# Scores of a mixture of attention heads: keys and a 94-wide band of relative positions, rows ordered by query

## The chip, the cores and the metric

One core of one Trainium2 chip runs the whole program. The metric is the device time of one execution in microseconds (us). Engines are named as in the profile: PE (TensorE), with its weight loads as PEld, DVE (VectorE), ACT (ScalarE), POOL (GpSimd) and SP (SyncE, which here only issues transfers).

## The reference, cut to what matters

The model turns 64 images into 49 tokens each, joins 32 text tokens (81 tokens of width 256 a sequence), runs one causal attention, then a mixture of attention heads (`_moa`: 8 experts, two of them gated on for a token), then a mixture of 16 feed-forward experts. The change lies in `_moa`, here with 81 positions, head width 128 and a table of 129 relative positions:

```python
gates = _topk_gates(x @ gate_w, 2)
q = (einsum('bsd,edh->bseh', x, q_w) + q_b) * HD ** -0.5
k = x @ k_w + k_b
v = x @ v_w + v_b
scores = einsum('bqeh,bkh->beqk', q, k)
rel_s = einsum('bqeh,rh->beqr', q, rel_table)
rel_idx = clip(pos[None, :] - pos[:, None], -64, 64) + 64
scores = scores + take_along_axis(rel_s, rel_idx[None, None], axis=-1)
p = softmax(scores, axis=-1)
ctx = einsum('beqk,bkh->bqeh', p, v)
out = einsum('bqeh,ehd,bqe->bqd', ctx, o_w, gates)
```

So a row (query, expert) needs 81 scores with keys, and, for key k, its product with the table's row for k minus q. A query needs 81 neighbouring offsets of the 161 that occur (-80 to 80); which 81 they are shifts by one from a query to the next.

## The kernel before, in words

Sixteen groups of four sequences (NB = 4, GT = 324 tokens) go through one loop body; the first and the last group have bodies of their own. Each engine has its own program, and semaphores join them. The order of work is written out by hand: the feed-forward experts of the *previous* group are cut into 32 units ("up" and "down" halves of 16 experts, `UNITS`), and `fill(n)` on PE, ACT, DVE and SP puts the next n of them between the dependent steps of the present group. A unit is six matmuls of 324 columns on PE. `FILL_S2` counts the units ahead of the loop over the four sequences in the stage described next.

The stage of the mixture ("s2" in the code) runs so for a group:

- PE makes the queries of the 8 experts (L718), ACT adds the bias and writes them to `qeT`, 324 columns an expert (L983), in the order expert, then token.
- A sequence has 648 rows (8 experts x 81 queries), taken as six tiles of 108 rows, which therefore cut across experts. PE multiplies each tile by `krel` (L734): the 81 keys and all 161 offsets, 242 columns. Two tiles fill a PSUM bank. ACT (L991, banks 0 and 2 of a sequence's three) and DVE (L1370, bank 1) copy them to `sr`.
- The 81 offsets of a row start at a place that depends on its query. No engine shifts a row by its own amount, so the 161 offset products go to DRAM (`rel_scratch`, L423) and come back skewed (L410, `rel_back`): the source steps one element less than a row's length from row to row. As a tile cuts across experts, this takes six transfers a sequence (`PIECES`), of 81, 27, 54, 54, 27 and 81 rows for each of two tiles.
- SP issues these in order: out 0; gates out; out 1, back 0; gates in; out 2, back 1; out 3, back 2; back 3; then the feed-forward gates that the next units need (`load_gate`, L374).
- The gates of the mixture travel too: PE transposes them (L764), ACT copies them (L1018), L428 writes them to DRAM, L434 reads them back as 24 rows of 108.
- Sequence 0's softmax begins on DVE (L1398 add, L1399 maximum, L1400 subtract); the sequences 1 to 3 use POOL for the add (L1114, `s2_sum`) and the subtraction (L1119, `s2_less_max`), with the maximum on DVE between them (L1375, `s2_top`). ACT takes exp (L999, `s2_soft`), DVE the sum (L1380, `s2_total`) and the factor with the gates (L1385 to L1389, `s2_factor`).
- PE transposes the probabilities (L745), ACT copies them (L1004, `p2_out`), PE multiplies by the values (L754), ACT writes `ctxT` (L1009, `ctx_out`).

While the four sequences' scores are copied out, PE runs the next group's patch embedding (L472). Each engine takes its work in program order: ACT reaches `p2_out(b)` only after `s2_soft(b+1)`, and DVE reaches `s2_total(2)` only after the feed-forward step (L1262, L1230) that stands ahead of it.

Of the kernel before, what the change touches and what calls it, by code (L numbers as in the profile page):

```python
# [18 lines left out]
F32 = mybir.dt.float32  # L19
F32R = mybir.dt.float32r  # L20
BF16 = mybir.dt.bfloat16
ALU = mybir.AluOpType
# [4 lines left out]
T = NPATCH + NTEXT  # L27
# [4 lines left out]
NB = 4  # L32
# [12 lines left out]
KW = T + RW  # L45
EF, FH = 16, 128
PT = 108
NP = HC * T // PT
# [5 lines left out]
FILL_LN, FILL_S2 = 7, 4  # L54


PIECES = [(e, q, (e * T + q) // PT, (e * T + q) % PT, min(T - q, PT - (e * T + q) % PT))
          for e in range(EA // 2) for q in range(T) if q == 0 or (e * T + q) % PT == 0]
# [15 lines left out]
def build(nc, A, out):  # L74
    ctx = ExitStack()
    with ctx:
# [59 lines left out]
        scores_room = sb("scores_room", [PT, NB * NP * T])  # L136
        s1 = scores_room[:].rearrange("p (s c i t) -> p s c i t", s=2, c=DC, i=NP)
# [9 lines left out]
        krel = sb("krel", [128, NB, KW])  # L147
# [7 lines left out]
        sr = sr_q8[0:PT]  # L155
# [7 lines left out]
        gate_pairs = sb("gate_pairs", [PT, NB, NP])  # L163
        s2max = sb("s2max", [PT, NB, NP])
        s1max = s2max[:].rearrange("p (s c) i -> p s c i", s=2)
        s2fac = sb("s2fac", [PT, NB, NP])
        p2T = p1T[:, 0:EA * T]
# [15 lines left out]
        gate_rows = ctxT[0:NB * NP].rearrange("p e t -> p (e t)")[:, EA * GT - PT:EA * GT]  # L183
# [30 lines left out]
        rel_dram = nc.dram_tensor("rel_scratch", [NB, EA * T, RW], F32, kind="Internal")  # L214
        gate2_dram = nc.dram_tensor("gate2_scratch", [EF, GT], F32, kind="Internal")
        gate_dram = nc.dram_tensor("gate_scratch", [NB, EA, T], F32, kind="Internal")
# [22 lines left out]
        relb_in = [signal(f"relb_in{b}", 16 * len(PIECES)) for b in range(NB)]  # L239
        gates_out = signal("gates_out", 16)  # L240
        gates_in = signal("gates_in", 16)
# [107 lines left out]
        def _(sp):  # L349
# [27 lines left out]
            def body(g, do_b, do_next):  # L377
# [38 lines left out]
                fill(1 + FILL_LN + 1)  # L416
                sp.wait_ge(qe_ps.sem, qe_ps.at(g, EA))
                sp.dma_start(turns[:, :], A["moa_ow"]).then_inc(moa_ow_in.sem, 16)
                for b in range(NB):
# [3 lines left out]
                    sp.dma_start(rel_dram.ap()[b].rearrange("(i p) r -> p i r", p=PT),  # L423
# [1113 lines left out]
```

## Time and profile before

| | us |
|---|---|
| median of 3 runs (lowest, highest) | 2001.57 (2001.4, 2004.1) |
| the profiled execution | 2007.51 |
| its span, first to last instruction | 2005.7 |
| PE busy in it | 1869.5 (93%) |
| DVE, ACT, POOL busy | 1175.1, 779.7, 344.0 |

Busy time of PE counts matmuls that overlap in the pipeline, so it says that PE seldom stands still, and not how near it is to its peak. The rows of the timeline give a start, a length, engine, line, output and inputs, the number of instructions merged, and in brackets the engine's idle time before it and what ended it.

### The profile page before, as it was taken

What the parts mean: (1) busy time and instruction counts of PE and PEld (TensorE: products, weight loads), DVE (VectorE), ACT (ScalarE), POOL (GpSimd) and SP (SyncE); (2) the same over time, 40 slices, a digit from 0 to 9 for tenths busy, and PEclk for the clock granted to TensorE, in tenths of its full rate; (3) what the DMA queues carried; (4) which work ended last, traced back from release to release, by engine and by line L of the source; (5) the groups of instructions that cost most, each with busy time, mean ns of one, the idle gap of its engine ahead of it and who ended that gap; (6) DMA issues with size and microseconds to landing.
All of it is one profiled execution on the core that took longest, in us unless ns stands there. A gap on an engine that the chain in (4) does not pass through costs nothing.

```text
span 2005.7 us, 40625 instructions
## 1 busy us (share of the span) xinstructions
PE 1869.5 (93%) x15072; PEld 1542.9 (77%) x15072; DVE 1175.1 (59%) x3027; ACT 779.7 (39%) x1697; POOL 344.0 (17%) x342
## 2 busy tenths in 40 slices
PE   6688999999999999999999999999999999999987
PEld 5566878778787877878788787887878787787867
DVE  3637566475656747565574646647565674756544
ACT  2234343344433344344344333434433344434322
POOL 1112021121202112121121202112120211212110
PEclk8579999999999999999999999999999999999988
DMA  3321312323131222312223131232313123230222
GB/s 102 94 72 48 104 32 71 82 80 92 48 95 45 74 82 76 91 44 79 62 80 84 49 102 37 74 82 80 92 46 93 49 74 82 76 95 29 78 51 60
DMA packets 154126, 144.74 MB, mean 72 GB/s; under 512 B 70753, under 2 KB 141802, under 8 KB 149866
## 3 DMA queue, kind: packets, MB, share of 16 engines
q1 hardware_dynamic: 152042, 136.84, 25.2%
q10 hardware_dynamic: 1920, 5.31, 0.8%
q8 instruction: 152, 2.49, 0.5%
q14 instruction: 12, 0.10, 0.0%
HBM read 109.60 MB, written 32.51 MB: 71 GB/s over the span
## 4 chain that ended last, share of the span: by engine, by line
PE 53%; issue 21%; DVE 11%; DMA 4%; POOL 4%; ACT 3%; SPq 2%; DVEq 0%; POOLq 0%; ACTq 0%
PE pa L718 7%; PE pa L734 6%; PE pa L619 4%; PE pa L632 3%; PE pa L519 3%; PE pa L678 2%; PE pa L645 2%; PE p_up L543 2%; SPq L410 2%; PE pa L472 2%; PE pa L507 2%; PE p_acc L557 2%; DMA rel_scratch<-sr 2%; PE p_up L544 2%; PE p_up L545 2%
## 5 line engine op out<-in xcount | busy, mean ns | idle before, releaser
L906 ACT ACTIVATE hid_hi<-gated 128x324 fp32r<-128x324 f32 x256 | 120.3, 470 | 214.9 <-PE p_acc L560 136.3
L557 PE MATMUL p_acc<-hid_hi,w_hi 128*128 128x324 f32 x512 | 193.2, 377 | 4.5 <-DVE hid_lo L1230 3.5
L1104 POOL TENSOR_TENSOR scores_room<-scores_room,s2max 108x486 f32<-108x486 f32 x128 | 128.3, 1002 | 328.9 <-DVE s2max L1319 328.9
L1230 DVE SCALAR_TENSOR_TENSOR hid_lo<-gated,hid_hi 128x324 fp32r<-128x324 f32 x256 | 174.2, 680 | 14.8 <-ACT hid_hi L906 14.8
L793 PE MATMUL pa<-turns,ctxT 128*108 128x256 f32 x768 | 175.2, 381 | 0.5 <-ACT ctxT L1009 0.5
L543 PE MATMUL p_up<-xn_hi,w_hi 128*128 128x324 f32 x512 | 174.4, 341 | 0.0
L1262 DVE SCALAR_TENSOR_TENSOR gated<-p_up,ff_b,gate 128x324 f32<-128x324 f32 x256 | 140.7, 550 | 53.2 <-PE p_up L545 38.8
L734 PE MATMUL pa<-krel,qeT 128*108 128x242 f32 x768 | 163.5, 369 | 0.0
L1370 DVE COPY sr<-pa 108x484 f32<-108x484 f32 x64 | 42.3, 661 | 206.4 <-PE pa L734 206.4
L544 PE MATMUL p_up<-xn_hi,w_lo 128*128 128x324 f32 x512 | 161.4, 315 | 0.0
L545 PE MATMUL p_up<-xn_lo,w_hi 128*128 128x324 f32 x512 | 160.3, 313 | 0.0
L559 PE MATMUL p_acc<-hid_hi,w_lo 128*128 128x324 f32 x512 | 160.0, 312 | 0.0
L560 PE MATMUL p_acc<-hid_lo,w_hi 128*128 128x324 f32 x512 | 159.7, 312 | 0.0
L793 PEld LDWEIGHTS pa<-turns,ctxT 128*108 128x108 f32 x768 | 130.4, 173 | 35.7 <-issue 5.9
L1114 POOL TENSOR_TENSOR sr<-sr,scores_room 108x486 f32<-108x486 f32 x48 | 60.3, 1255 | 558.2 <-DMA scores_room<-rel_scratch 558.0
L1088 POOL TENSOR_TENSOR rstd<-vareps,neg_half 108x3 f32<-108x3 f32 (+1 forms) x48 | 48.5, 1011 | 609.5 <-DVE vareps L1175 405.7
L734 PEld LDWEIGHTS pa<-krel,qeT 128*108 128x108 f32 x768 | 131.5, 173 | 27.2
L718 PE MATMUL pa<-nT,turns 128*128 128x324 f32 x512 | 142.2, 436 | 0.0
L939 ACT ACTIVATE p1T<-pa 81x432 f32<-81x432 f32 x192 | 94.8, 524 | 87.3 <-PE pa L632 86.8
L718 PEld LDWEIGHTS pa<-nT,turns 128*128 128x128 f32 x512 | 96.2, 190 | 39.6
L1422 DVE TENSOR_TENSOR moa_x<-src,pa 108x512 f32<-108x512 f32 x16 | 11.0, 687 | 191.3 <-PE pa L794 191.3
L557 PEld LDWEIGHTS p_acc<-hid_hi,w_hi 128*128 128x128 f32 x512 | 97.0, 189 | 30.9 <-issue 14.5
(170 smaller groups left out, 3843.0 us busy)
## 6 DMA issues: line engine op xcount, KB each, us to landing
gate<-gate_scratch SPq DMA_DIRECT2D x224, 162.0 KB, 3.4
rel_scratch<-sr SPq DMA_DIRECT2D x64, 407.5 KB
turns<-moa_qw_in SPq DMA_DIRECT2D x16, 1024.0 KB, 6.8
turns<-moa_ow_in SPq DMA_DIRECT2D x16, 1024.0 KB, 4.9
xT<-x_in SPq DMA_DIRECT2D x16, 588.0 KB, 5.1
turns<-alibi_in SPq DMA_DIRECT2D x16, 410.1 KB
scores_room<-rel_scratch SPq DMA_DIRECT2D x128, 51.3 KB
out<-src ACTq DMA_DIRECT2D x16, 324.0 KB
```

What stands on the lines that cost most here:

```text
L543: mm(up, w1_hi[:, e, c, :], xn2_hi[:, c, :], start=(c == 0), stop=False)
L544: mm(up, w1_lo[:, e, c, :], xn2_hi[:, c, :], start=False, stop=False)
L545: last = mm(up, w1_hi[:, e, c, :], xn2_lo[:, c, :], start=False, stop=(c == DC - 1))
L557: mm(p_acc[m][:, 0:GT], w2_hi[:, e, cols], hid_hi[:, e % 2, :], start=(e == 0), stop=False)
L559: mm(p_acc[m][:, 0:GT], w2_lo[:, e, cols], hid_hi[:, e % 2, :], start=False, stop=False)
L560: last = mm(p_acc[m][:, 0:GT], w2_hi[:, e, cols], hid_lo[:, e % 2, :], start=False, stop=False)
L718: last = mm(pa[i][:, 0:GT], moa_qw[:, c, e, :], nT[:, c, :], start=(c == 0), stop=(c == DC - 1))
L734: last = mm(pa[n % 4][0:PT, i * KW:(i + 1) * KW], qeT[:, b, (2 * j + i) * PT:(2 * j + i + 1) * PT], krel[:, b, :], start=True, stop=True)
L793: mm(dst, ctxT[:, e, t * TT:(t + 1) * TT], moa_ow[:, e, :], start=(e == 0), stop=False)
L1104: nc.gpsimd.tensor_tensor(s1[:, b % 2, c], s1[:, b % 2, c], s1max[:, b % 2, c].unsqueeze(2).broadcast_to((PT, NP, T)), ALU.subtract).then_ ...
L1230: V.scalar_tensor_tensor(hid_lo[:, e % 2, :], gated[:, e % 2, :], 0.0, hid_hi[:, e % 2, :].bitcast(F32), ALU.max, ALU.subtract).then_inc(h ...
L1262: V.scalar_tensor_tensor(gated[:, e % 2, :], p_up[e % 2][:, 0:GT], ff_b1[:, e:e + 1], gate[:, e % RING, :], ALU.add, ALU.mult).then_inc(hi ...
```

## The change

Rows are ordered by query, then expert. A tile holds 14 neighbouring queries with all 8 experts, 112 rows; six tiles start at queries 0, 27, 54, 13, 40 and 67, so that queries 13, 40 and 67 are computed twice. A tile of 14 queries needs only 81 + 13 = 94 offsets, and the matmul reads 94 columns from the keys (13 of them unused) and 94 from the offsets: 188 columns in place of 242. `krel` holds the keys of the four sequences and one copy of the offsets. The rows written to DRAM have 94 elements, and each tile comes back with one transfer, still six a sequence. The gates go to DRAM from `gates1` itself, ahead of the transposition, in runs of 8 elements; they come back as two transfers of 12 rows of 112. ACT writes the queries with a step of 8 elements, and `ctx_out` reads PSUM with such a step. One unit of feed-forward work is moved from behind the patch embedding to the front of the scores (a `fill(1)` on PE and on ACT there, and on DVE ahead of its copy of sequence 0); the scores now wait for all eight experts' queries.

```diff
-FILL_LN, FILL_S2 = 7, 4
+QW = 14
+Q0 = [27 * i + 13 * h for h in range(2) for i in range(3)]
+NW = T + QW - 1
+KW = 2 * NW
+P2 = EA * QW
+FILL_LN, FILL_S2 = 7, 3
...
-        krel = sb("krel", [128, NB, KW])
+        krel = sb("krel", [128, GT + RW])
...
-                    for e, q, tile, row, rows in PIECES:
-                        skewed = bass.AP(tensor=rel_dram, offset=(b * EA * T + e * T + q) * RW + T - 1 - q,
-                                         ap=[[RW - 1, rows], [EA // 2 * T * RW, 2], [1, T]])
-                        sp.dma_start(relb[row:row + rows, b, tile:tile + NP // 2 + 1:NP // 2, :],
-                                     skewed).then_inc(relb_in[b].sem, 16)
+                    for i in range(NP):
+                        skewed = bass.AP(tensor=rel_dram, offset=(b * NP + i) * P2 * NW + QW - 1,
+                                         ap=[[EA * NW - 1, QW], [NW, EA], [1, T]])
+                        sp.dma_start(relb[:, b, i, :], skewed).then_inc(relb_in[b].sem, 16)
...
-                fill(1 + FILL_LN + 1)
+                fill(1 + FILL_LN + 1 + 1)
...
-                    sp.dma_start(rel_dram.ap()[b].rearrange("(i p) r -> p i r", p=PT),
-                                 sr[:, b, :, T:KW]).then_inc(rel_out[b].sem, 16)
+                    sp.dma_start(rel_dram.ap()[b].rearrange("i p r -> p i r"), sr[:, b, :, NW:KW]).then_inc(rel_out[b].sem, 16)
                     if b == 0:
-                        sp.wait_ge(g1T_act.sem, g1T_act.at(g, 1))
-                        sp.dma_start(gate_dram.ap().rearrange("b e t -> e b t"),
-                                     gates1T.rearrange("e (b t) -> e b t", b=NB)).then_inc(gates_out.sem, 16)
+                        sp.wait_ge(gates1_dve.sem, gates1_dve.at(g, 1))
+                        sp.dma_start(gate_dram.ap().rearrange("b t e -> t b e"), gates1[:, :, :]).then_inc(gates_out.sem, 16)
...
-                        sp.dma_start(gate_rows[:, :], bass.AP(tensor=gate_dram, offset=0,
-                                                              ap=[[PT, NB * NP], [1, PT]])).then_inc(gates_in.sem, 16)
+                        for h in range(2):
+                            rows = slice(3 * NB * h, 3 * NB * (h + 1))
+                            sp.dma_start(gate_rows[rows, :], bass.AP(tensor=gate_dram, offset=Q0[3 * h] * EA,
+                                                                 ap=[[T // 3 * EA, 3 * NB], [1, P2]])).then_inc(gates_in.sem, 16)
...
-                        if n < 3:
-                            pe.wait_ge(qe_act.sem, qe_act.at(g, EA - 2 + n))
+                        if n == 0:
+                            pe.wait_ge(qe_act.sem, qe_act.at(g, EA))
...
-                            last = mm(pa[n % 4][0:PT, i * KW:(i + 1) * KW],
-                                      qeT[:, b, (2 * j + i) * PT:(2 * j + i + 1) * PT], krel[:, b, :],
+                            q0 = Q0[2 * j + i]
+                            keys, offsets = krel[:, b * T:b * T + NW], GT + T - QW - q0
+                            both = bass.AP(tensor=keys.tensor, offset=keys.offset,
+                                           ap=[keys.ap[0], [offsets - b * T, 2], [1, NW]])
+                            last = mm(pa[n % 4][0:P2, i * KW:(i + 1) * KW],
+                                      qeT[:, b, q0 * EA:(q0 + QW) * EA], both,
                                       start=True, stop=True)
...
+                fill(1)
...
-                    A_(qeT[:, :, e * T:(e + 1) * T], pa[(e + 3) % 4][:, 0:GT].rearrange("p (b t) -> p b t", b=NB),
+                    A_(qeT[:].rearrange("p b (t e) -> p b t e", e=EA)[:, :, :, e], pa[(e + 3) % 4][:, 0:GT].rearrange("p (b t) -> p b t", b=NB),
...
-                        A_(ctxT[:, 4 * i:4 * i + 4, b * T:(b + 1) * T], pa[2 + i][:, 0:4 * T].rearrange("p (e t) -> p e t", e=4),
+                        A_(ctxT[:, :, b * T:(b + 1) * T].rearrange("p e (s q) -> p s e q", s=3)[:, :, :, 13 * i:13 + 14 * i],
+                           pa[2 + i][:, 0:3 * P2].rearrange("p (s q e) -> p s e q", s=3, e=EA)[:, :, :, 0:13 + i],
...
-                    for b in range(NB):
-                        V.tensor_copy(krel[:, b, T + T - 1 - MAXP:T + T + MAXP], rel)
...
+                    V.tensor_copy(krel[:, GT + T - 1 - MAXP:GT + T + MAXP], rel)
...
-                gates_of(T, NB, EA, 1, gates1[:, :, :], gates1_dve, lambda: s2_out(0))
+                def fill_and_scores():
+                    fill(1)
+                    s2_out(0)
+                gates_of(T, NB, EA, 1, gates1[:, :, :], gates1_dve, fill_and_scores)
```

## Rows read from the trace of the kernel before

**Rows 1.** The page, chain that ended last: shares of the span by engine.
```profile
PE 53%; issue 21%; DVE 11%; DMA 4%; POOL 4%; ACT 3%; SPq 2%; DVEq 0%; POOLq 0%; ACTq 0%
```

**Rows 2.** Chain of waits in the ninth group: start, us, what.
```profile
1043.95 0.15 PE p_acc L559
...
1058.25 8.72 PE pa L718 x32
1066.97 4.90 PE pa L734 x24
...
1072.53 5.08 PE pa L734 x24
1077.61 3.99 PE pa L472 x24
```

**Rows 3.** PE's waits, whole span: us in total, times, longest.
```profile
PE pa L754 <- ACT p1T L1004: 31.7, 31, 3.0
```

**Rows 4.** Timeline of PE and ACT, ninth group.
```profile
1086.75 0.72 PE L745 MATMUL pa<-ident,sr 108*81 108x108 f32 x6
...
1093.35 1.36 PE L754 MATMUL pa<-p1T,v 81*128 81x324 f32 x4 [1.29 <-ACT p1T L1004]
...
1067.01 0.53 ACT L983 ACTIVATE qeT<-pa,moa_qb 128x324 f32<-128x324 f32 x1 [0.56 <-PE pa L718]
...
1091.99 0.61 ACT L999 ACTIVATE sr<-sr 108x486 f32<-108x486 f32 x1 [2.04 <-POOL sr L1119]
```

**Rows 5.** Timeline of DVE, ninth group.
```profile
1084.16 0.67 DVE L1389 TENSOR_TENSOR sr<-sr,s2fac 108x486 f32<-108x486 f32 x1
...
1085.61 0.65 DVE L1375 TENSOR_REDUCE s2max<-sr 108x6 f32<-108x486 f32 x1
...
1091.42 0.55 DVE L1262 SCALAR_TENSOR_TENSOR gated<-p_up,ff_b,gate 128x324 f32<-128x324 f32 x1 [0.55 <-DMA gate<-gate_scratch]
...
1092.64 0.66 DVE L1380 TENSOR_REDUCE s2fac<-sr 108x6 f32<-108x486 f32 x1 [0.26 <-ACT sr L999]
```

**Rows 6.** Timeline of SP's issues, ninth group.
```profile
1070.05 0.33 SPq L423 DMA_DIRECT2D rel_scratch<-sr  x1
1073.02 0.29 SPq L428 DMA_DIRECT2D gate_scratch<-nT  x1
1073.48 0.29 SPq L423 DMA_DIRECT2D rel_scratch<-sr  x1
1073.89 2.98 SPq L410 DMA_DIRECT2D scores_room<-rel_scratch  x6
1076.92 0.37 SPq L434 DMA_DIRECT2D ctxT<-gate_scratch  x1
1077.45 0.29 SPq L423 DMA_DIRECT2D rel_scratch<-sr  x1
...
1081.50 6.30 SPq L410 DMA_DIRECT2D scores_room<-rel_scratch  x12
1087.92 1.29 SPq L374 DMA_DIRECT2D gate<-gate_scratch  x3
```

**Rows 7.** SP's waits, whole span: us in total, times, longest.
```profile
SPq L410 <- DMA rel_scratch<-sr: 19.8, 29, 1.7
```

**Rows 8.** Transfers from 1074.5 to 1076.0, all of 644 bytes: packets, MB, share of 16 engines.
```profile
q1 hardware_dynamic: 446, 0.29, 74.4%
```

**Rows 9.** The same from 1080.8 to 1081.6, reads of 324 bytes.
```profile
q1 hardware_dynamic: 337, 0.10, 56.4%
```

**Rows 10.** The same from 1073.6 to 1074.1, the gates' writes of 324 bytes.
```profile
q1 hardware_dynamic: 40, 0.01, 12.9%
```

**Rows 11.** Page, part 6: a transfer of feed-forward gates, median us from issue to landing.
```profile
gate<-gate_scratch SPq DMA_DIRECT2D x224, 162.0 KB, 3.4
```

**Rows 12.** PE by stretch ahead of L718, groups 5 and 9 of 15: us, PE busy, granted clock, DMA.
```profile
577.00:581.00 4.00, 4.00 (x25) 1.00 0.00 0
...
1055.10:1058.20 3.10, 3.10 (x17) 0.55 0.00 0
```

More of the change, by code:

```diff
@@ L53 @@
 GATES_AT = 2
-FILL_LN, FILL_S2 = 7, 4
-PIECES = [(e, q, (e * T + q) // PT, (e * T + q) % PT, min(T - q, PT - (e * T + q) % PT))
-          for e in range(EA // 2) for q in range(T) if q == 0 or (e * T + q) % PT == 0]
+FILL_LN, FILL_S2 = 7, 3
 RING, DIRECT = 3, 2
@@ L162, in build @@
         relb = scores_room[:].rearrange("p (b i t) -> p b i t", b=NB, i=NP)
[L163 to L167, printed above, removed]
+        gate_pairs = sb("gate_pairs", [P2, NB, NP])
+        s2max = sb("s2max", [P2, NB, NP])
+        s1max = s2max[0:PT].rearrange("p (s c) i -> p s c i", s=2)
+        s2fac = sb("s2fac", [P2, NB, NP])
+        p2T = p1T[:, 0:NP * P2]
         ctxT = sb("ctxT", [128, EA, GT])
@@ L212, in build @@
         p_acc = [bank(f"p_acc{i}") for i in range(2)]
-        rel_dram = nc.dram_tensor("rel_scratch", [NB, EA * T, RW], F32, kind="Internal")
+        rel_dram = nc.dram_tensor("rel_scratch", [NB, NP, P2, NW], F32, kind="Internal")
         gate2_dram = nc.dram_tensor("gate2_scratch", [EF, GT], F32, kind="Internal")
-        gate_dram = nc.dram_tensor("gate_scratch", [NB, EA, T], F32, kind="Internal")
+        gate_dram = nc.dram_tensor("gate_scratch", [NB, T, EA], F32, kind="Internal")
         w_first = signal("w_first")
@@ L238, in build @@
         rel_out = [signal(f"rel_out{b}", 16) for b in range(NB)]
-        relb_in = [signal(f"relb_in{b}", 16 * len(PIECES)) for b in range(NB)]
+        relb_in = [signal(f"relb_in{b}", 16 * NP) for b in range(NB)]
         gates_out = signal("gates_out", 16)
-        gates_in = signal("gates_in", 16)
+        gates_in = signal("gates_in", 32)
         out_free = signal("out_free", 16)
@@ L691, in body @@
                     pe.wait_ge(w_late.sem, W_LATE)
[L692 removed]
+                    pe.wait_ge(const_done.sem, 2)
                 for b in range(NB):
@@ L744, in p2_transposes @@
                         for j in range(NP // 2):
-                            last = nc.tensor.transpose(pa[i][0:T, j * PT:(j + 1) * PT], sr[:, b, NP // 2 * i + j, 0:T],
-                                                       ident[0:PT, 0:PT])
+                            last = nc.tensor.transpose(pa[i][0:T, j * P2:(j + 1) * P2], sr[:, b, NP // 2 * i + j, 0:T],
+                                                       ident[0:P2, 0:P2])
                         last.then_inc(p2T_ps.sem, 1)
@@ L978, in body @@
                 act.wait_ge(k2_ps.sem, k2_ps.at(g, 1))
-                A_(krel[:, :, 0:T], pa[1][:, 0:GT].rearrange("p (b t) -> p b t", b=NB), ACT.Identity,
-                   bias=moa_kb[:, 0:1]).then_inc(k2_act.sem, 1)
+                A_(krel[:, 0:GT], pa[1][:, 0:GT], ACT.Identity, bias=moa_kb[:, 0:1]).then_inc(k2_act.sem, 1)
                 for e in range(EA):
                     act.wait_ge(qe_ps.sem, qe_ps.at(g, e + 1))
-                    A_(qeT[:, :, e * T:(e + 1) * T], pa[(e + 3) % 4][:, 0:GT].rearrange("p (b t) -> p b t", b=NB),
+                    A_(qeT[:].rearrange("p b (t e) -> p b t e", e=EA)[:, :, :, e], pa[(e + 3) % 4][:, 0:GT].rearrange("p (b t) -> p b t", b=NB),
                        ACT.Identity, scale=HD ** -0.5,
@@ L1003, in p2_out @@
                         act.wait_ge(p2T_ps.sem, p2T_ps.at(g, 2 * b + i + 1))
-                        A_(p2T[:, 4 * i * T:4 * (i + 1) * T], pa[i][0:T, 0:4 * T], ACT.Copy).then_inc(p2T_act.sem, 1)
+                        A_(p2T[:, 3 * i * P2:3 * (i + 1) * P2], pa[i][0:T, 0:3 * P2], ACT.Copy).then_inc(p2T_act.sem, 1)
                 def ctx_out(b):
```

37 lines of the change are left out of this document (18 added, 19 removed).

## The prediction

> **What bounds the kernel now.** The page's chain comes first: PE and "issue", the time between PE's pipelined matmuls, hold 74% of the span, DVE 11%, DMA, POOL and ACT 11% together [rows 1]. So PE sets the pace, except in some stage where others do. PE's list of waits says which: 31.7 us in 31 waits, two a group, stand before L754, the product with the values, for ACT's copy `p2_out` [rows 3]. That is the stage the change edits. PE's work of the change lies in its first half, where PE never waits; the waits lie in its second half. The question is how much of a gain in the first half survives them.
>
> The ninth group shows what they wait for. PE stood still 1.29 us before sequence 1's L754 [rows 4]. ACT could not copy, as it stood in its program order at exp of sequence 2 (L999), 2.04 us idle for POOL [rows 4]. DVE waited too: 0.55 us at L1262 for feed-forward gates that a transfer brings, and then took the sum of sequence 2 (L1380) at 1092.64, which ends in the probabilities of sequence 2 and, through `s2_top(3)`, in POOL's and ACT's work on sequence 3 [rows 5]. Those gates are issued last in SP's order, at 1087.92, after 24 skewed reads [rows 6]. So two chains run beside PE: from softmax to softmax over DVE, POOL and ACT, and SP's list of transfers, which joins it at L1262.
>
> **PE's own saving.** In the chain the 24 instructions (12 matmuls of two) of L734 take 4.90 us, 204 ns each at 242 columns; L472 takes 3.99 us for 24, 166 ns at 196 columns [rows 2]. The slope is 0.83 ns a column, so 188 columns give 160 ns: 44 ns less, times 48 instructions a group, 2.1 us a group, 34 us in sixteen. That is the most that the change can bring, apart from waits that vanish. The four more weight columns, 108 to 112, are hidden under 160 ns of streaming.
>
> **The moved unit.** Six matmuls of 324 columns, 0.15 us apart in the chain [rows 2]: 0.9 us. PE does it either way. At its new place it covers the wait for the eighth expert's queries: ACT's copy begins at 1067.01 and takes 0.53 [rows 4], so PE, free at 1066.97, would stand some 0.6 us without it. With a step of 8 elements ACT may write slower; no row has such a step. Below: no change. Above: twice, 1.06 us, which for the eight copies still fits L718's pace, 8.72 / 8 = 1.09 us an expert [rows 2], and shows 0.25 us a group behind the last. I take nothing, and keep 4 us for the range. At its old place the unit covered sequence 0's softmax, which ends at 1084.83 (L1389) [rows 5]. That chain must shorten with PE's time, or PE waits there.
>
> **The transfers.** Each read back is issued after the write of its sequence has landed. Three things move.
> (1) SP began the reads at 1073.89 not because the write was late (it was issued at 1070.05) but because the gates' write stood ahead, waiting until 1073.02 for PE's transposition behind two sequences of scores [rows 6]. The change sends the gates earlier. Sequence 0's rows are ready some 0.3 us later than before (0.9 for the unit, less 12 x 44 ns), sequence 1's 0.2 us earlier; their write need not wait for the gates any more, and SP reaches the reads at about 1073.0: 0.9 us earlier.
> (2) The writes are 672 packets of 376 bytes for 648 of 644. A packet of 644 costs 16 x 1500 ns x 74.4% / 446 = 40 ns of a DMA engine [rows 8], a read of 324 costs 16 x 800 x 56.4% / 337 = 21 ns [rows 9], a write of 324 costs 16 x 500 x 12.9% / 40 = 26 ns [rows 10]. A write of 376 lies at 28. The shares say more: 74.4% is 12 of 16 engines and 56.4% is 9, steady while there is work. With the same engines a write takes 672 x 28 / 12 = 1.6 us for 2.2, a read back 672 x 21 / 9 = 1.6 as before. Together 3.2 us a sequence, under the 3.5 that SP needs to issue them (2.98 for six, 0.29 and gaps [rows 6]). So SP's waits for landed writes, 19.8 us in all [rows 7] or 1.2 a group, should nearly go. I take 1.0 of it.
> (3) The gates' return costs one issue more, 1077.45 - 1076.92 = 0.5 us [rows 6], and their write becomes 324 packets of 32 bytes for 32: at no more than 26 ns over 9 engines 0.9 us of flow, ahead of sequence 1's rows, inside (2)'s slack; bounds 0 and 0.9.
> Sum for the feed-forward gates: -0.9 - 1.0 + 0.5 = -1.4 us; they land some 3.4 us after issue [rows 11] either way.
>
> Why 12 and 9? 108 rows divide into 12 equal parts, and 81, 54 and 27 into 9, the largest counts up to 16. The Trainium skill has this as a rule ("DMA: Bandwidth & Descriptors", "Why a DMA increments its semaphore by 16 and not by 1"): a transfer runs on the largest number of engines up to 16 that divides the slowest dimensions of both its sides. By that rule the new write (112 rows) would get 16 engines and the new read (14 against 112) 14, so that the first read would begin 0.2 us sooner and the time would be some 3 us lower than the sum below; the sum goes by 12 and 9.
>
> **The softmax chain.** The tiles keep 486 elements a row, so its operations cost what they cost. Sequence 0 starts about 1 us earlier. DVE now does the unit with L1262 ahead of `s2_factor(0)` instead of behind it: that puts some 1 us in front of it. PE comes to the first probabilities (L745, 1086.75 before [rows 4]) 2.4 us sooner, at about 1084.3, and DVE has them (L1389, done at 1084.83 before [rows 5]) 1 us sooner from the transfers and 1 us later from the exchange less what L1262 waited behind it, at 1083.8 to 1084.8: a wait of 0 to 0.5 us, which the later ones take in. `s2_top(1)`, behind both in either order (1085.61 before [rows 5]), comes at about 1084.3, and from it sequence 2's exp (1091.99 [rows 4]) at 1090.1 to 1090.7: 1.3 to 1.9 earlier, 1.6 at the middle.
>
> **Sum.** In the second half PE could be 2.1 us earlier (plus 0.3 of a wait that vanishes), the softmax chain 1.6, the gates at L1262 1.4. The last one sets the end: sequence 2's sum moves from 1092.64 to about 1091.2, and PE's waits before L754 grow by what PE saved beyond that. The longer products (336 columns for 324, transposes of 112 for 108) hide in those waits but for sequence 3's, under 0.1 us. So 1.4 us x 16 groups = 22.4 us. For the first group, which has no such gates but hangs on the same transfers, and the last, I take the same. Setting up `krel` with 3 copies for 12 lies before the first group's path and counts nothing. The profiled execution would go from 2007.5 to 1985.1; it lies 5.9 us above the median of the runs, which would go from 2001.6 to 1979.
>
> **The clock.** Ahead of L718, after short matmuls and a wait, the granted clock is 0.55 in the ninth group and 1.00 in the fifth [rows 12]; the first is the 1.2 GHz level for most of the stretch. Six of the 15 groups I looked at show it, at some 1.5 us each (3.1 us that would take 1.7). Which ones has no cause in the code that I see. I take the same number after; none or twelve would be 9 us either way, and 5 us is what I keep.
>
> **Rivals.**
> *All of PE's saving comes through* (chance 0.17): SP issues quicker with less in flight (the reads' 0.5 us apart become 0.44), gates 2 us earlier. For: in the ninth group twelve reads took 6.30 us, six 2.98 [rows 6], so the pace varies. Against: L1262 already waits. 2.1 to 2.4 us a group: 34 to 38 us, 1965.
> *Nothing moves but PE* (0.17): SP reaches the reads no earlier, because the 32-byte writes or the 1 MB weight load in front hold sequence 0's rows; gains of (1) vanish and only 0.5 us a group is left: 8 us, 1994. For: the wait for landed writes is real [rows 7].
> *Small packets are dear* (0.08), the one on the other side. If a write of 376 bytes cost twice a write of 644, 80 ns, a sequence's write would take 672 x 80 / 12 = 4.5 us for 2.2; four in a row put 9 us on SP's list where 1.4 were won, 7.6 a group, 2120. It decides from about 0.4 us more a write (47 ns a packet). Against: writes of 324 cost 26 ns [rows 10]. The Trainium skill speaks for it ("DMA: Bandwidth & Descriptors", "Specifications"): below 512 bytes a transfer is said to read, modify and write. The trace of before does not bear that out for 324-byte writes to DRAM.
> *No change* (0.05): the waits before L754 grow by all that PE saves, 2.1 us a group, because `s2_factor(0)` behind L1262 is late: within 4 us of 2001.6.
> The forecast has the rest, 0.53; alone it spans 1970 to 1988.
>
> **Chances and range.** A measurement of this kernel tells 0.2%, 4 us, from no change. Faster: 0.53 + 0.17 + most of 0.17, 0.85. Same: 0.05 and a little of the third, 0.07. Slower: 0.08. The range takes in the first two rivals and the clock's 5 us: 1962 to 1998, leaving out the last two and a tail at the bottom.
>
> **What would show it.** L734 at some 160 ns apart in the chain; SP's first skewed read some 6 us after L718's end instead of 6.9; hardly a wait of L410 for `rel_scratch`; the feed-forward gates issued some 19.5 us after L718's end instead of 21; PE's waits before L754 larger in sum than 31.7 us, by about 0.7 us a group. Wrong if those waits are small (all comes through), or if L410 waits longer than before (dear packets), or if PE waits before L745 or L734.

## The result: 7.2% slower, and the profile after

The changed kernel takes 2149.12 us (median of 4 runs, 2145.71 to 2152.81), the kernel before 2002.84 beside it: a ratio of 1.072, 95% interval 1.0699 to 1.074. I had said 1979. The profiled execution has a span of 2147.2 us, 8.8 us a group more than before (141.5 / 16).

The page's chain, by engine and by line, has a new name at its head. SP's issues of the skewed reads (L412, which was L410) hold 14% of the span; before, SP was no entry of that size [rows 1].

```profile
PE 43%; issue 20%; SPq 15%; DVE 9%; DMA 6%; ACT 4%; POOL 2%; DVEq 0%; POOLq 0%; ACTq 0%
SPq L412 14%; PE pa L719 7%; PE pa L620 4%; PE pa L633 3%; PE pa L520 3%; DMA rel_scratch<-sr 3%; DMA gate<-gate_scratch 2%; PE pa L679 2%; PE pa L646 2%; PE p_up L544 2%; PE pa L508 2%; PE p_up L546 2%; PE p_up L545 2%; PE p_acc L558 2%; PE pa L654 2%
```

SP's timeline of the ninth group answers to [rows 6] line by line. Start, length, engine, line:

```profile
1133.35 0.34 SPq L419 DMA_DIRECT2D turns<-moa_ow_in  x1
1137.03 0.33 SPq L424 DMA_DIRECT2D rel_scratch<-sr  x1
1137.85 0.30 SPq L428 DMA_DIRECT2D gate_scratch<-gates  x1
1138.94 0.30 SPq L424 DMA_DIRECT2D rel_scratch<-sr  x1
1140.38 5.00 SPq L412 DMA_DIRECT2D scores_room<-rel_scratch  x6
1145.43 0.94 SPq L435 DMA_DIRECT2D ctxT<-gate_scratch  x2
1146.54 0.33 SPq L424 DMA_DIRECT2D rel_scratch<-sr  x1
1146.91 4.98 SPq L412 DMA_DIRECT2D scores_room<-rel_scratch  x6
1152.00 0.47 SPq L424 DMA_DIRECT2D rel_scratch<-sr  x1
1152.52 9.91 SPq L412 DMA_DIRECT2D scores_room<-rel_scratch  x12
1162.55 1.40 SPq L376 DMA_DIRECT2D gate<-gate_scratch  x3
```

Six reads take 5.00 us for 2.98, twelve 9.91 for 6.30. Over the four sequences that is 19.9 us of SP's list for 12.3, though a sequence still has six reads and moves about the same bytes. The feed-forward gates, last in the list, go out at 1162.55, 29.2 us after SP was let past the queries (L419); it was 21. The distribution of one issue (minimum, median and maximum in ns, over all 384) says the same:

```profile
L412 SPq DMA_DIRECT2D scores_room<-rel_scratch x384: 784/786/964, 110.5 to 2061.0; - x192
```

What waits for the list is seen in the lists of waits of PE and of DVE (us in total, times, longest). PE before the product with the values, 31.7 in [rows 3], is at 99.1; DVE waits 75.9 us for feed-forward gates and 62.9 for sequence 0's reads.

```profile
PE pa L759 <- ACT p1T L1009: 99.1, 17, 7.1
PE p_acc L558 <- DVE hid_lo L1237: 29.2, 35, 1.3
PE pa L750 <- DVE sr L1395: 21.3, 17, 3.7
```

```profile
DVE gated L1269 <- DMA gate<-gate_scratch: 75.9, 17, 5.3
...
DVE sr L1408 <- DMA scores_room<-rel_scratch: 62.9, 16, 4.2
DVE s2max L1381 <- POOL sr L1121: 57.3, 33, 2.9
```

One group's chain, piece by piece, shows how it passes. It runs through 24 issues of L412, from 1140.38 to 1162.43, then through the gates' transfer into DVE:

```profile
1137.03 3.34 DMA rel_scratch<-sr
1140.38 0.84 SPq L412
...
1161.64 0.79 SPq L412
1162.43 0.05 issue
1162.55 3.26 DMA gate<-gate_scratch
1165.83 0.55 DVE gated L1269
```

DVE took that step 5.09 us late, so ACT's `hid_hi` was late, and behind it in ACT's order `p2_out`; PE stood 5.24 us before L759 (bracket of the first row below, PE's timeline). Around this wait PE was slow as well: the windows (us, busy time by engine, granted clock) show 1.00 through the queries and 0.50, the 1.2 GHz level, in the stretch behind the wait. It had fallen ahead of it: from 1160.5 on the matmuls of a feed-forward unit stand 0.27 us apart instead of 0.15, after waits of 0.84, 1.20 and 0.96 us. The mean granted clock of the run fell from 0.965 to 0.934.

```profile
1167.28 2.61 PE L759 MATMUL pa<-p1T,v 81*128 81x336 f32 x4 [5.24 <-ACT p1T L1009]
```

```profile
1124.00:1134.40 10.40, 10.30 (x45) 7.39 (x43) 2.14 (x19) 6.93 (x9) 0.00 (x0) 1.00 0.05 6
...
1166.00:1171.00 5.00, 3.72 (x9) 2.83 (x10) 4.47 (x10) 2.55 (x6) 1.00 (x1) 0.50 0.10 35
```

What the change was made of did come. A block of 24 score matmuls starts at 1134.32 and the next line follows at 1138.32, 167 ns each for 204 [rows 2]:

```profile
1134.32 4.08 PE L739 MATMUL pa<-krel,qeT 128*112 128x188 f32 x24
1138.32 0.73 PE L770 MATMUL p_up<-ident,gates 81*8 81x81 f32 x8
```

### The profile page after: what moved, and what is told of

Same layout as the page of the kernel before. It is cut to its first block, busy times and chain, and to the rows that moved or that the text cites. A ratio compares the mean times of both kernels' runs of the same rounds, so it can differ in the third digit from the quotient of the medians.

```text
span 2147.2 us, 40632 instructions
## 1 busy us (share of the span) xinstructions
PE 1886.3 (88%) x15072; PEld 1563.0 (73%) x15072; DVE 1152.2 (54%) x3018; ACT 812.8 (38%) x1697; POOL 339.7 (16%) x342
## 4 chain that ended last, share of the span: by engine, by line
PE 43%; issue 20%; SPq 15%; DVE 9%; DMA 6%; ACT 4%; POOL 2%; DVEq 0%; POOLq 0%; ACTq 0%
SPq L412 14%; PE pa L719 7%; PE pa L620 4%; PE pa L633 3%; PE pa L520 3%; DMA rel_scratch<-sr 3%; DMA gate<-gate_scratch 2%; PE pa L679 2%; PE pa L646 2%; PE p_up L544 2%; PE pa L508 2%; PE p_up L546 2%; PE p_up L545 2%; PE p_acc L558 2%; PE pa L654 2%
## 5 line engine op out<-in xcount | busy, mean ns | idle before, releaser
L558 PE MATMUL p_acc<-hid_hi,w_hi 128*128 128x324 f32 x512 | 202.1, 395 | 30.0 <-DVE hid_lo L1237 29.2
L1269 DVE SCALAR_TENSOR_TENSOR gated<-p_up,ff_b,gate 128x324 f32<-128x324 f32 x256 | 140.9, 551 | 132.3 <-DMA gate<-gate_scratch 75.9
L759 PE MATMUL pa<-p1T,v 81*128 81x336 f32 x256 | 107.9, 553 | 99.1 <-ACT p1T L1009 99.1
L544 PE MATMUL p_up<-xn_hi,w_hi 128*128 128x324 f32 x512 | 181.8, 355 | 0.0
L1237 DVE SCALAR_TENSOR_TENSOR hid_lo<-gated,hid_hi 128x324 fp32r<-128x324 f32 x256 | 166.9, 652 | 25.0 <-ACT hid_hi L912 25.0
L1121 POOL TENSOR_TENSOR sr<-sr,scores_room 112x486 f32<-112x486 f32 x48 | 54.5, 1136 | 688.2 <-DMA scores_room<-rel_scratch 688.2
L1376 DVE COPY sr<-pa 112x376 f32<-112x376 f32 x64 | 35.2, 549 | 202.8 <-PE pa L739 199.9
L759 PEld LDWEIGHTS pa<-p1T,v 81*128 81x128 f32 x256 | 54.9, 230 | 122.0 <-ACT p1T L1009 105.5
L988 ACT ACTIVATE qeT<-pa,moa_qb 128x324 f32<-128x324 f32 x128 | 109.3, 854 | 67.8 <-PE pa L719 67.8
L739 PE MATMUL pa<-krel,qeT 128*112 128x188 f32 x768 | 130.8, 325 | 2.4 <-ACT qeT L988 0.9
```

Of the source, the lines that this page charges most:

```text
L544: mm(up, w1_hi[:, e, c, :], xn2_hi[:, c, :], start=(c == 0), stop=False)
L558: mm(p_acc[m][:, 0:GT], w2_hi[:, e, cols], hid_hi[:, e % 2, :], start=(e == 0), stop=False)
L759: mm(pa[2 + i][:, 0:3 * P2], v2[:, b, :], p2T[:, 3 * i * P2:3 * (i + 1) * P2], start=True, stop=True).then_inc(ctx_ps.sem, 1)
L1237: V.scalar_tensor_tensor(hid_lo[:, e % 2, :], gated[:, e % 2, :], 0.0, hid_hi[:, e % 2, :].bitcast(F32), ALU.max, ALU.subtract).then_inc(h ...
L1269: V.scalar_tensor_tensor(gated[:, e % 2, :], p_up[e % 2][:, 0:GT], ff_b1[:, e:e + 1], gate[:, e % RING, :], ALU.add, ALU.mult).then_inc(hi ...
```

## Experiments

All reads below are of the same scratch; the kernel before lay at 2002.7 to 2006.1 us (medians) beside these runs. A time without a ratio is that of a single run. Even reads, 8 x 14, by expert and the shapes by themselves ask what makes a read dear to issue.

**Even reads.** One line:

```diff
-                                         ap=[[EA * NW - 1, QW], [NW, EA], [1, T]])
+                                         ap=[[NW - 1, P2], [1, T]])
```

> The changed kernel with one edit: each of the six reads of a sequence steps evenly through 112 DRAM rows (one step) in place of 14 steps of 8; it leaves the skew wrong, so the relative scores are other rows' values. Same number of reads, packets and bytes. Theory A (SP's issue of a read is dear, 0.79 us instead of 0.35, because the source is walked in two levels, 14 by 8, and the destination in one of 112): the issue falls to 0.3 to 0.4 us, reads stand 0.4 to 0.5 us apart, and the time falls to where the prediction had it, 1970 to 1995. Theory B (it is dear because 14 DMA engines take part instead of 9): 112 even rows get 16, so the issue stays at 0.79 or more and the time near 2149. Theory C (the issue is not the cause; small packets or a late write are): time within 15 us of 2149.

Measured: 2006.76 us. This kernel leaves out the skew that the scores need. The 24 reads (rows of SP's timeline, the last being the feed-forward gates) take 11.7 us a group for 19.9:

```profile
1066.68 0.34 SPq L419 DMA_DIRECT2D turns<-moa_ow_in  x1
1070.35 0.33 SPq L424 DMA_DIRECT2D rel_scratch<-sr  x1
...
1074.28 2.67 SPq L412 DMA_DIRECT2D scores_room<-rel_scratch  x6
...
1078.32 2.95 SPq L412 DMA_DIRECT2D scores_room<-rel_scratch  x6
...
1081.79 6.04 SPq L412 DMA_DIRECT2D scores_room<-rel_scratch  x12
1087.94 1.30 SPq L376 DMA_DIRECT2D gate<-gate_scratch  x3
```

Same bytes, same count, same work on the other engines: 142 us of the loss lie in how the reads are described. But it stops at the old time, and not at 1979; that is taken up further down.

**Eight steps of fourteen rows.**

```diff
-                                         ap=[[EA * NW - 1, QW], [NW, EA], [1, T]])
+                                         ap=[[QW * NW, EA], [NW - 1, QW], [1, T]])
```

> The changed kernel with the source of each read walked as 8 steps of 14 instead of 14 of 8; rows arrive in another order, so the relative scores are wrong. Theory A (two levels against one): the issue stays near 0.79 us and the time near 2149 (2130 to 2170). Theory B (number of engines): a source of 8 steps gives 8 engines, a share of the DMA engines near 0.5 at most, and an issue near 0.79 x 8 / 14 = 0.45 us; time below 2010.

Measured: 2097.84 us, an issue at 655 ns (median), 16.7 us of reads a group; the rows arrive in an order that the scores do not need. It is between the theories: two levels are still dear, but less so.

**By expert.** Eight reads a sequence, each of 14 rows x 6 tiles, the pattern in the same steps on both sides; the target rows lie 8 partitions apart:

```diff
-                    for i in range(NP):
-                        skewed = bass.AP(tensor=rel_dram, offset=(b * NP + i) * P2 * NW + QW - 1,
-                                         ap=[[EA * NW - 1, QW], [NW, EA], [1, T]])
-                        sp.dma_start(relb[:, b, i, :], skewed).then_inc(relb_in[b].sem, 16)
+                    for e in range(EA):
+                        skewed = bass.AP(tensor=rel_dram, offset=b * NP * P2 * NW + e * NW + QW - 1,
+                                         ap=[[EA * NW - 1, QW], [P2 * NW, NP], [1, T]])
+                        sp.dma_start(relb[e:P2:EA, b, :, :], skewed).then_inc(relb_in[b].sem, 16)
```

> The changed kernel with eight reads a sequence instead of six: one an expert, 14 rows of 6 tiles, so that source and destination step alike; same packets, same bytes, same 14 rows in the slowest step. Theory A: an issue of 0.3 to 0.4 us, 8 x 0.42 = 3.4 us a sequence instead of 5.0, 6.4 us a group less on SP's list; time 1990 to 2060, the better the more of the rest of the prediction holds. Theory B (14 engines): 0.79 us each, 32 of them, 6.6 us a group more: 2230 to 2270.

Measured: 2261.39 us, ratio 1.1282 (1.1249 to 1.1316). An issue costs the same 0.79 us with matched patterns, and there are 32 of them:

```profile
L412 SPq DMA_DIRECT2D scores_room<-rel_scratch x512: 785/789/1107, 113.0 to 2175.0; - x171
```

So the mismatch of levels, as I had put it, is not the cause by itself.

**Gates early.** The feed-forward gate units of SP put ahead of sequence 2's reads, nothing else:

```diff
+                        if b == NB - 1:
+                            fill(FILL_S2)
                         rel_back(b - 1)
...
-                fill(FILL_S2 + 2 * NB)
+                fill(2 * NB)
```

> The changed kernel with SP's next three feed-forward units (two loads of feed-forward gates) moved ahead of the reads of sequence 2. If DVE's wait for these gates at L1269 (5 us in the ninth group) is what ends the stage: that wait vanishes and the time falls by 2 to 4 us a group, to 2085 to 2117. If the reads of sequences 2 and 3 end it anyway: within 15 us of 2149.

Measured: 2121.18 us, between the two ranges. DVE's wait for these gates is gone from its list, but it now waits 95.1 us for POOL, that is, for the reads behind them (57.3 above). 28 of 146 us: a late list is late for everybody on it.

**The shapes by themselves.**

> The changed kernel with 57 probe reads added behind its last instruction, on SyncE alone: 19 shapes of read of the rel scratch into the gate tile, three of each, each waited for before the next. They write into a tile that nothing reads any more. Time: 2149 plus 57 landings of 2 to 3 us, so 2260 to 2320; only the issue time of each shape counts. Theory A (two levels of partitions at the source against one at the target are dear): 14 x 8 takes 0.79 us, 112 or 128 even rows 0.30 to 0.35, all plain ones of 8 to 28 rows 0.27 to 0.35. Theory B (14 rows in the slowest step are dear, as the descriptors are then written for 14 engines): 14 x 8, 14 rows, 14 rows x 2 and x 6, 28 x 2 and 56 x 2 all 0.65 to 0.80; 27 x 2, 9 x 2, even 112, 128 and all of 16 rows 0.27 to 0.40. Theory C (dear is every read with one row of the slowest step for each engine): 14 x 8, 16 x 7, 16 x 8, 14 and 16 rows x 6, 12 x 6, 13 x 6, 9 x 2 and 8 x 6 all 0.6 to 0.8; 28, 27 and 56 rows x 2 and even 112 and 128 at 0.27 to 0.40. Under B tiles of 16 queries would cure the change, under C they would not.

Measured: 2262.22 us. The rows are one line of the kernel each (minimum, median, maximum in ns of the three issues). In order: 14 steps of 8 rows; even 112; 16 x 7; 16 x 8; 8 x 16; 14 rows; 14 rows x 6 tiles; 27 rows x 2; 7 x 16. Even 128 rows, not shown, have 338 ns.

```profile
L459 SPq DMA_DIRECT2D gate<-rel_scratch x3: 791/807/833, 2153.1 to 2157.8; - x3
...
L463 SPq DMA_DIRECT2D gate<-rel_scratch x3: 304/328/331, 2160.2 to 2163.7; - x3
...
L467 SPq DMA_DIRECT2D gate<-rel_scratch x3: 550/591/641, 2165.4 to 2169.9; - x3
...
L471 SPq DMA_DIRECT2D gate<-rel_scratch x3: 515/525/542, 2171.9 to 2176.2; - x3
...
L475 SPq DMA_DIRECT2D gate<-rel_scratch x3: 574/596/609, 2178.4 to 2182.9; - x3
...
L479 SPq DMA_DIRECT2D gate<-rel_scratch x3: 307/313/318, 2185.2 to 2188.2; - x3
...
L487 SPq DMA_DIRECT2D gate<-rel_scratch x3: 307/308/308, 2194.4 to 2197.9; - x3
...
L495 SPq DMA_DIRECT2D gate<-rel_scratch x3: 265/265/265, 2204.6 to 2207.6; - x3
...
L523 SPq DMA_DIRECT2D gate<-rel_scratch x3: 728/760/818, 2239.4 to 2244.3; - x3
```

Theories B and C fall: 14 plain rows are as cheap as 128. All patterns that walk the partitions in one even step of one lie at 0.26 to 0.34 us, all that split them into two levels at 0.53 to 0.81, those with 14 or 7 in the outer level dearest. Fourteen rows x 6 tiles onto *neighbouring* partitions cost 308 ns, onto partitions 8 apart 789 (the run before). Matched step for step with its source, a dear read's slowest step on the SBUF side is 7, 8, 14 or 16 partitions; a cheap one's is one. That is their common trait, but not the only one: on the DRAM side, too, the slowest step of every dear read is long (657 to 1504 elements), and that of the cheap ones one row (93 or 94). A load of the changed kernel speaks against the DRAM side. It reads feed-forward weights from rows 4096 elements apart onto 128 neighbouring partitions, and is cheap:

```profile
L369 SPq DMA_DIRECT2D gated<-ff_w_in x8: 327/328/351, 13.2 to 69.7; - x8
```

That load has one level only. What in the issue takes the time, and why 14 costs more than 16, no run here shows.

**Rows by expert inside a tile.** If the trait is the cause, the change can be had without the price: order a tile's rows expert by expert, so that one expert's 14 rows lie on neighbouring partitions.

```diff
-                    A_(qeT[:].rearrange("p b (t e) -> p b t e", e=EA)[:, :, :, e], ...
+                    A_(qeT[:, :].rearrange("p (h n e q) -> p h n e q", h=2, e=EA, q=QW)[:, :, :, e, :], tiles,
...
+                                         ap=[[NW - 1, QW], [P2 * NW, NP], [1, T]])
+                        sp.dma_start(relb[e * QW:(e + 1) * QW, b, :, :], skewed).then_inc(relb_in[b].sem, 16)
```

> The changed kernel with the rows of a tile in the other order, expert by expert (14 queries of expert 0, then 14 of expert 1): still tiles of 14 queries with 8 experts, a band of 94 positions and the same products on TensorE. ScalarE writes the queries tile by tile (336 columns an expert for 324), and a read back takes one expert of all six tiles, 14 rows x 6, onto 14 neighbouring partitions: eight reads a sequence. The gates go out after their transposition, as in the kernel before, behind the second write. Theory P (a read is dear when its target is not a run of neighbouring partitions in one even step): 0.31 us an issue, as the probe of 14 rows x 6 had (0.308), 32 a group, some 10.5 us of SyncE a group for 20; by the two points even rows (24 x 0.43 us, 2007) and changed kernel (24 x 0.79, 2149), 1990 to 2015. Theory N (it was the 14 rows, or the six tiles in one read, that made the eight reads of the strided kernel cost 0.79): 32 x 0.79 again and 2230 to 2265.

Measured: 2043.15 us, ratio 1.0194 (1.0173 to 1.0215). P holds and N falls, by nearly 200 us: the same 32 reads a group of the same bytes as in the kernel by expert, 392 ns each for 789.

```profile
L412 SPq DMA_DIRECT2D scores_room<-rel_scratch x512: 312/392/1680, 111.5 to 1963.4; - x171
```

My number for P, 1990 to 2015, was too low by 28 us or more: in a stream an issue costs 0.39 and not the 0.31 of a lone probe, and 32 reads take 14.8 us of SP's list, 3.1 more than the 24 even ones.

> The expert-by-expert rows, and the three feed-forward gate units of SyncE put ahead of the third sequence's reads instead of behind the fourth's. If SyncE's list with cheap reads still lands the feed-forward gates after DVE wants them (DVE waited 24.8 us in 14 groups for them with even reads), this takes off up to 1.5 us a group: 1965 to 1995, 10 to 25 below the kernel it is made from. If PE's pace holds it by then, no difference beyond 5 us.

Measured: 2036.43, ratio 1.0158 (1.0132 to 1.0184): some 7 us off, for 10 to 25, with intervals that overlap, and well above the range of 1965 to 1995. As in the earlier run with early gates, the wait moves to the reads.

> The expert-by-expert rows with the moved feed-forward unit at its old place, behind the gates' product. My prediction held the move for worth nothing within 4 us (it covers a wait of PE for the eighth expert's queries of 0.6 us, and takes the cover from the first softmax). Theory P as before: within 10 us of the kernel it is made from. If the move pays, it is slower here by up to 10 us; if the unit ahead of DVE's factor costs, faster by as much.

Measured: 2049.94, ratio 1.0222 (1.0194 to 1.025). The interval overlaps that of the kernel it is made from, so the moved unit is worth between nothing and some 10 us, on the gain's side.

**Is it SP's list?** In the three runs that follow ScalarE issues sequence 1's reads:

```diff
+                act.wait_ge(rel_out[1].sem, rel_out[1].at(g, 16))
+                for i in range(NP):
...
+                    act.dma_start(relb[:, 1, i, :], skewed).then_inc(relb_in[1].sem, 16)
```

> The changed kernel with nothing altered but who issues the six reads back of sequence 1: ScalarE, behind its last copy of scores, waiting for that write itself; SyncE keeps the other eighteen. They cost 0.79 us an issue there too, 5 us of ScalarE a group, where it stood idle some 3 us before the first exponential. If SyncE's list of issues is what sets the end (20 us of reads a group), the list is 5 us shorter and 3 to 5 us a group come back, less up to 2 for ScalarE: 2070 to 2110. If it is the transfers themselves (bytes, packets, DRAM) or another engine, the time stays at 2149 or rises to 2180.

Measured: 2112.90, ratio 1.0547 (1.0512 to 1.0582), 36 us less, just outside the range of 2070 to 2110. The bytes and packets are the same, so the list counts, and not the traffic alone; that a second queue carries a part of them is a difference this run does not separate. The list is 5 us a group shorter, 80 in all, and less than half of it came back: L412 now waits 64.8 us for landed writes, for 17.9.

> The kernel before with only the six reads of sequence 1 issued by ScalarE, as a yardstick: what a shorter list of SyncE is worth without the change. In its ninth group TensorE stood 1.3 us before the product with the values, and 31.7 us in all; the most to be won is that, some 30 us: 1972 to 1995. If ScalarE's first exponential, which starts 0.4 us behind DVE's numbers, is delayed by the 3 us of issues, the time rises to 2005 to 2020. Beside the previous kernel's time it tells whether the shorter products on TensorE are worth anything once SyncE is not in the way.

Measured: 2032.65, ratio 1.0148 (1.0102 to 1.0193). That is above both forecasts. SP wins little, as L410 now waits 64.3 us for landed writes, for 19.8 [rows 7]. ScalarE loses more: behind its last copy of scores the six issues take 4.56 us, and its copy of the patch embedding comes after 4.19 us without other work (ACT's timeline):

```profile
1087.48 4.56 ACTq L1024 DMA_DIRECT2D scores_room<-rel_scratch  x6
1092.16 0.42 ACT L858 ACTIVATE normed_room<-pa,tok_b1h 128x196 f32<-128x196 f32 x1 [4.19 <-PE pa L472]
```

> The expert-by-expert rows with the feed-forward gate units early, and ScalarE issues the eight reads of sequence 1 (0.39 us each, 3.2 us a group); SyncE's list of a group goes: two writes, gates, reads of 0, gates back, two writes, gate units, reads of 2 and 3. In the kernel that it is made from, TensorE stood 3.1 us in the ninth group before sequence 1's product with the values, behind the late reads of sequence 2. With SyncE's list some 3.5 us shorter most of that vanishes: 2036 less 40 to 55, that is 1980 to 1996, under the kernel before. If ScalarE's 3.2 us delay the first exponential as much as the list gains: 2020 to 2040.

Measured: 2015.76, ratio 1.0068 (1.0038 to 1.0098). Neither number. SP's timeline suggests why: two gate units hold SP for 4.21 us, most of it for a free buffer, in front of sequence 2's reads, an order that I had made. The last two runs below test it.

```profile
1080.61 0.88 SPq L424 DMA_DIRECT2D rel_scratch<-sr  x2
1081.60 4.21 SPq L376 DMA_DIRECT2D gate<-gate_scratch  x2
1085.86 6.93 SPq L412 DMA_DIRECT2D scores_room<-rel_scratch  x16
```

**Why 2007 and not 1979?** In the even reads' timeline above the first read goes out 3.9 us after the first write (1074.28 less 1070.35), and 7.6 after SP is let past the queries, for 6.0 in my sum. The suspect was the megabyte of output weights (L419) in front of that write. Two kernels issue it behind the last reads instead:

```diff
-                sp.dma_start(turns[:, :], A["moa_ow"]).then_inc(moa_ow_in.sem, 16)
                 for b in range(NB):
...
                 rel_back(NB - 1)
-                fill(FILL_S2 + 2 * NB)
+                fill(FILL_S2)
+                sp.wait_ge(qe_ps.sem, qe_ps.at(g, EA))
+                sp.dma_start(turns[:, :], A["moa_ow"]).then_inc(moa_ow_in.sem, 16)
+                fill(2 * NB)
```

> The reads step evenly through 112 rows (another skew than the scores need), as in the run at 2006.8, and the 1 MB load of the output weights (moa_ow), which stood on SyncE ahead of the first write, comes behind the last read and the feed-forward gates. Open after the reads' price: why this kernel is at 2007 and not at the predicted 1979. Theory W: its six reads take 2.7 to 2.95 us as before, but they start 7.6 us after the eighth expert's queries for the 6.0 forecast, as the first write, queued behind the megabyte, lands 3.9 us after its issue. With the load late it lands some 1 us sooner and all behind it too: 16 to 28 us less, 1978 to 1992. Rival: something else on DVE, POOL or TensorE holds it at 2007 (1 us a group or less would change): 1998 to 2010.

> The kernel before with the same load behind the last read. There SyncE held the first read for the gates' write, which waits for TensorE's transposition until 3.0 us after the first write was issued, so the load's end is covered: within 8 us of 2003 (by W: the first read can start 0.5 us sooner at most).

Measured: 2012.43 (ratio 1.0031, 1.0012 to 1.0051) and 2007.13 (1.0008, 0.9995 to 1.0022). Theory W falls: no gain. DVE waits 32.7 us for the feed-forward gates, with even reads alone 24.8; that the load now competes with them is not shown. With nothing in front of it a write still takes 3.6 us to land (issue to landing, minimum, median, maximum over 64), and the first read starts 3.6 us after the write:

```profile
DMA to landing us min/median/max: 3.2/3.6/4.6
```

```profile
1073.50 0.33 SPq L422 DMA_DIRECT2D rel_scratch<-sr  x1
...
1077.09 2.72 SPq L412 DMA_DIRECT2D scores_room<-rel_scratch  x6
```

That is what SP waited for before, too: write at 1070.05, read at 1073.89, 3.84 us [rows 6]. The last packets of that write moved at about 1073.1, and SP was through with the second write at 1073.77 and still held the read for 0.12 us. So the gates' wait in between cost nothing, since the landing was as late.

**A faster version.** The rows by expert, ScalarE's reads of sequence 1, and SP's gate units between the reads of sequences 2 and 3; with the weight load late, and with the load at its old place:

```diff
-                fill(FILL_S2)
                 rel_back(2)
+                fill(FILL_S2)
                 rel_back(3)
```

> The expert-by-expert rows (computing what the reference asks), sequence 1's reads issued by ScalarE, the feed-forward gate units between sequence 2's and 3's reads, and the load of the output weights behind the last read. By theory W sequence 0's reads start 1 us sooner, and the gate units no longer stand in front of sequence 2's reads: 2016 less 15 to 30, 1985 to 2000. If TensorE's pace behind the first exponential is set elsewhere: 2010 to 2018.

> The kernel with two queues and the feed-forward gate units between sequence 2's and 3's reads, but with the 1 MB load at its old place, ahead of the first write: it tells which of the two edits brought 2016 to 1996. In the one with the load early and the units ahead of sequence 2's reads, SyncE stood 4.2 us in the ninth group for those two gate loads. Since moving the load did nothing in the kernel before (2007.1 for 2006.1) and nothing good with even reads (2012 for 2007), I expect the units to be the cause: 1994 to 2002. If it was the load: 2012 to 2018.

Measured: 1995.92 us, ratio 0.9957 (0.9944 to 0.997), and 1997.89, ratio 0.9975 (0.9953 to 0.9996). Both lie just below the kernel before, by 0.4% and 0.3%. The second differs from the kernel at 2015.76 (ratio 1.0068) in the order of the units alone, so the order does it; between the two places of the load the intervals overlap. DVE's waits for POOL, which adds what the reads bring to the scores, show the same (the kernel at 2015.76, then the one at 1997.89):

```profile
DVE s2max L1391 <- POOL sr L1131: 34.7, 16, 2.9
```

```profile
DVE s2max L1391 <- POOL sr L1131: 7.3, 7, 1.1
```

## Why the prediction was wrong

**The step that failed** is (2) of "The transfers". It set a sequence's flow against "the 3.5 that SP needs to issue them (2.98 for six ...)" and carried SP's 2.98 us over to the new reads without an entry of its own. I costed packets, bytes and engines of the new pattern, and took its issue as unchanged because the count was unchanged. It went from 2.98 to 5.00 for six. The old price was that of an even step; no row of before had two levels on the partitions, so nothing there bounded the new price from above, and the sum should have said so. Of the 9.7 us by which the feed-forward gates left later than I had them (29.2 for 19.5), 7.6 are the reads (19.9 less 12.3). Across kernels the time follows the reads' share of SP's list nearly one to one: 11.7, 16.7, 19.9 and 26.6 us a group (even, 8 x 14, changed, by expert) give 2007, 2098, 2149 and 2261, that is 1.13, 1.01 and 1.05 us a group for each microsecond added. The rows by expert inside a tile, which change more than the reads (14.8 us, 2043), add 0.73.

The Trainium skill bears on it: by "Perfetto Trace Analysis", "DMA Instruction — HWDGE (DVE, Sync)", the interval that the trace gives an issue covers the generation of its descriptors, and not the movement of data. The probes agree, as far as they go: 112 rows of the same bytes take 328 ns in even steps and 807 in 14 x 8. The same page names a sequencer full of issues as one of the ways to be bound by transfers ("What 'DMA-bound' means"), as SP was here.

**Two smaller terms failed as well**, and by the sum they are why even reads give 2007 and not 1979. (1) said that the reads would start 0.9 us earlier once the gates' wait was gone. They started 7.0 us after SP passed the queries, for 6.9 before and 6.0 forecast. Of that, 0.3 is the first write itself, which went out 3.7 us after the queries (before 3.05, forecast some 3.35). The rest is the write's own landing, 3.3 to 3.6 us, which stood right behind the gates' wait. I had worked out the flow (1.6 us) and taken it for the landing. With the load late the write goes out at 1073.50, packets move from about 1074.4 to 1076.0 (the gates' small ones among them), and the read goes out at 1077.09: the flow was right, and 0.9 us in front of it and 1.1 behind it were missing. The rest of (2), "SP's waits for landed writes should nearly go", did not come for the same reason: L412 waits 17.9 us in all for them, 21.0 with even reads, for 19.8 [rows 7]. Together 0.9 + 1.0 us x 16 groups is 30 us, which brings 1979 to 2009, where the even reads stand at 2007; their feed-forward gates went out 21.3 us after the queries, for 19.5 forecast. The rival "Nothing moves but PE" (1994) had SP's reads no earlier, as it came, but blamed the 32-byte writes or the weight load; moving the load gained nothing.

A wait was sized too small besides. PE was to wait 0 to 0.5 us a group before the first probabilities (L745, now L750). It waits 21.3 us in all there, 1.3 a group, and 15.4 with even reads, for 4.3 before.

**Right in its mechanism:** the chain of consequence. SP's list joins DVE at the feed-forward gates, and through ACT's order PE's waits before the product with the values grow. They grew from 31.7 to 99.1 us, by 4.2 us a group for the 0.7 forecast. PE's own saving came (167 ns for 160 forecast, 37 ns x 48 = 1.8 us a group for 2.1), and is lost in those waits. The gates' return cost 0.94 for 0.37, near the 0.5 more in (3). ACT's strided write of the queries was bounded by twice its time and took 0.85 us for 0.53, without holding PE up measurably (0.9 us in all).

**The rival on the other side, small packets, was wrong**; that the time came out near its 2120 is chance. A stretch of nothing but 376-byte writes, from 1138.1 to 1138.9 (packets, MB, share of 16 engines):

```profile
q1 hardware_dynamic: 369, 0.14, 84.4%
```

That is 16 x 800 x 84.4% / 369 = 29 ns a packet, for 28 in my sum and 40 for 644 bytes before. A share of 84.4% is also more than 12 of 16 engines could give (75%), so on the number of engines the trace sides with the Trainium skill's rule ("DMA: Bandwidth & Descriptors", "Why a DMA increments its semaphore by 16 and not by 1") and not with the 12 that I took. (By that rule the write's flow would be 672 x 28 / 16 = 1.2 us for 1.6, so the prediction's 0.2 us for it should have been 0.4.) From the write's issue to the read is 3.35 us in the ninth group for 3.84 before, and the later issue of the write (0.6 us) took that back.

**The clock** was to stay: it fell (0.934 for 0.965). In the ninth group it was down behind PE's shorter waits, and still at the 1.2 GHz level when PE came back from 5.24 us of waiting. So it goes with the waits; whether it is why a microsecond on SP's list costs a little more than one was not tested.

## What to carry to other kernels

When a transfer's pattern changes, price its issue as well as its flow and its landing, from a row with the same number of levels on the partitions; where there is none, measure it alone before anything is built on it. Order rows so that a transfer lands on neighbouring partitions in one even step: here the order of two factors inside a tile, with what it brought along, was worth some 100 us (2149 to 2043). And when a wait is taken away, look what ends just behind it: a write's landing had been hidden behind the gates' wait, ended as late, and gave nothing back.

## What the runs showed of the hardware

- An issue by itself costs SyncE 264 to 338 ns (medians) for 8 to 128 rows in one even step of neighbouring partitions, and 525 to 807 for two levels; 14 rows x 6 on partitions 8 apart cost 789 in a stream. Bytes hardly matter: 14 rows (4.4 KB) take 313 ns, 112 rows x 6 (213 KB) 311.
- In a stream on one queue even reads cost 0.39 us (14 rows x 6) and 0.43 us (112 rows) at the median, for 0.31 and 0.33 by themselves, and up to 1.7.
- ScalarE pays about the same for an issue as SyncE (0.42 and 0.39 us median in the kernel with two queues at 2016 us).
- A write of 247 KB to DRAM lands 2.9 to 4.6 us after its issue. The median is 3.4 us in the changed kernel and 3.6 with even reads, where a megabyte stands in front of the first of four writes, and 3.6 where it comes behind them.
